# A Macaron layer with gated-delta attention: full block inverses by five repeated products, and output projection and second FFN in halves behind every chunk

**Profile.** The page is one execution under the profiler, slowest core; times in us unless marked ns, Lnnn a source line. Parts: engine busy times, 40 slices in busy tenths (PEclk is TensorE's granted clock), DMA queues, the critical chain, the costliest instruction groups (busy, mean ns, idle before and its releaser), DMA issues.

```text
span 1006.2 us, 29524 instructions; the slowest of 8 cores (987.3 to 1006.2 us)
## 1 busy us (share of the span) xinstructions
PE 737.8 (73%) x11088; PEld 426.6 (42%) x11088; DVE 616.6 (61%) x978; ACT 397.9 (40%) x677; POOL 321.3 (32%) x536
## 2 busy tenths in 40 slices
PE   3683888855376998674778996847799966667776
PEld 3241333322365444244654443437444434664342
DVE  4353654884744898657338887573488866543342
ACT  2253565643233464342334563423245533332221
POOL 3121211422580242427402224274032342821110
PEclk9996998975567998955669999556799985577989
DMA  9877956662230552622125556222265542313652
GB/s 213 123 139 178 271 206 209 107 141 62 32 34 4 159 168 88 188 38 38 14 57 196 169 163 196 51 38 15 86 210 189 165 119 26 38 9 87 199 180 84
DMA packets 154363, 117.89 MB, mean 117 GB/s; under 512 B 111828, under 2 KB 116100, under 8 KB 153062
## 3 DMA queue, kind: packets, MB, share of 16 engines
q1 hardware_dynamic: 152544, 107.24, 38.1%
q0 software_dynamic: 1680, 8.77, 6.8%
HBM read 101.08 MB, written 32.05 MB: 132 GB/s over the span
## 4 chain that ended last, share of the span: by engine, by line
PE 42%; DMA 20%; SPq 16%; issue 8%; DVE 8%; ACT 3%; POOL 2%; DVEq 0%; ACTq 0%; POOLq 0%
PE ps L428 13%; DMA wring<-scr_w 8%; PE ps L373 7%; SPq L1488 7%; DMA scr_r<-R 4%; SPq L1393 3%; PE ps L630 3%; PE ps L525 2%; DMA R<-x 2%; PE ps L532 2%; SPq L1457 2%; DVE xs L890 2%; DVE xtmp L886 1%; DMA rhs<-scr_e 1%; DMA scr_t<-xb 1%
## 5 line engine op out<-in xcount | busy, mean ns | idle before, releaser
L428 PE MATMUL ps<-x2s,wring 128*128 128x512 bf16 x768 | 186.0, 391 | 13.4 <-DMA wring<-scr_w 10.5
L1253 POOL COPY tails<-rawt 128x3 f32<-128x3 f32 x96 | 29.7, 309 | 334.6 <-ACT rawt L1043 334.4
L1043 ACT ACTIVATE rawt<-ps 128x512 f32<-128x512 f32 x96 | 57.2, 596 | 171.1 <-PE ps L428 154.5
L428 PEld LDWEIGHTS ps<-x2s,wring 128*128 128x128 bf16 x768 | 71.9, 100 | 105.6 <-issue 32.0
L784 DVE SCALAR_TENSOR_TENSOR cacc<-rawt,cconvw,cacc 128x512 f32<-128x512 f32 x96 | 75.2, 783 | 27.3 <-ACT cacc L1044 25.8
L630 PE MATMUL ps<-wring,oT 128*128 128x512 bf16 x256 | 67.7, 394 | 25.2 <-DMA wring<-scr_w 23.9
L910 DVE CAST ipb<-ps 128x1024 bf16<-128x1024 f32 x32 | 39.2, 1225 | 74.6 <-PE ps L592 73.2
L786 DVE SCALAR_TENSOR_TENSOR cacc<-rawt,cconvw,cacc 128x512 f32<-128x512 f32 x96 | 75.3, 784 | 10.1
L753 DVE SCALAR_TENSOR_TENSOR R<-ps,R 128x512 f32<-128x512 f32 x64 | 42.9, 685 | 57.9 <-PE ps L375 57.5
L557 PE MATMUL ps<-gam,cselb 16*128 16x64 bf16 x512 | 32.1, 233 | 59.0 <-DVE qs L867 59.0
L1044 ACT ACTIVATE cacc<-ps,cconvb,cconvw 128x512 f32<-128x512 f32 x96 | 74.2, 773 | 0.0
(11 more groups left out here) (136 smaller groups left out, 1817.8 us busy)
## 6 DMA issues: line engine op xcount, KB each, us to landing
wring<-scr_w SPq DMA_DIRECT2D x224, 256.0 KB, 4.0
R<-x SPq DMA_DIRECT2D x16, 512.0 KB, 8.6
scr_r<-R SPq DMA_DIRECT2D x16, 512.0 KB, 6.3
R<-scr_r SPq DMA_DIRECT2D x16, 512.0 KB, 5.3
out<-R SPq DMA_DIRECT2D x16, 512.0 KB, 3.3
scr_x2t<-x2b SPq DMA_DIRECT2D x3, 1024.0 KB, 4.7
x2s<-scr_x2t SPq DMA_DIRECT2D x3, 1024.0 KB, 5.4
scr_w<-wk POOLq DMA_DIRECT2D x4, 512.0 KB, 20.7
```

The costliest lines, as they stand in the source:

```text
L428: mm = e.matmul(m.pp[tile_bank(sl, n)], slot[:, j * 128:(j + 1) * 128], m.x2s[:, j * 512:(j + 1) * 512], start=(j == 0), stop=(j == 7))
L1043: e.activation(raw[:, 3:515], bank, AF.Copy).then_inc(s.cvA, 1)
```

**Starting point.**

| | before |
|---|---|
| time, median of 3 runs | 1010.26 us (1008.79 to 1034.78) |
| profiled execution | 1007.74 us, span of its slowest core 1006.2 us |
| spans of the 8 cores | 987.3 to 1006.2 us |
| mean granted TensorE clock of the cores | 0.803 to 0.822 |
| PE, DVE, ACT, POOL busy (slowest core) | 737.8, 616.6, 397.9, 321.3 us |
| chain that ended last | PE 42%, DMA 20%, SPq 16%, issue 8%, DVE 8% |

**Task.**

```python
def _layernorm(x, axis=-1, eps=1e-5):
    m = jnp.mean(x, axis=axis, keepdims=True)
    v = jnp.var(x, axis=axis, keepdims=True)
    return (x - m) / jnp.sqrt(v + eps)
...
        B, T, D = (2, 2048, 1024)
        H, Kd = (16, 64)
        KS = 4
...
        def _causal_dwconv(x, w, b):
            C = x.shape[-1]
            y = jax.lax.conv_general_dilated(x.transpose(0, 2, 1), w, window_strides=(1,), padding=[(w.shape[-1] - 1, 0)], feature_group_count=C)
            return y.transpose(0, 2, 1) + b

        def _gated_delta_rule(q, k, v, g, beta):
            b, t, h, kd = q.shape
            S0 = jnp.zeros((b, h, kd, kd), q.dtype)

            def step(S, inp):
                q_t, k_t, v_t, g_t, b_t = inp
                Sk = jnp.einsum('bhkv,bhk->bhv', S, k_t)
                delta = jnp.einsum('bhv,bhk->bhkv', v_t, k_t) - jnp.einsum('bhv,bhk->bhkv', Sk, k_t)
                S = jnp.exp(g_t)[..., None, None] * S + b_t[..., None, None] * delta
                o_t = jnp.einsum('bhkv,bhk->bhv', S, q_t)
                return (S, o_t)
            xs = (q.transpose(1, 0, 2, 3), k.transpose(1, 0, 2, 3), v.transpose(1, 0, 2, 3), g.transpose(1, 0, 2), beta.transpose(1, 0, 2))
            _, o = jax.lax.scan(step, S0, xs)
            return o.transpose(1, 0, 2, 3)
...
        q = x @ Wq.T
        k = x @ Wk.T
        v = x @ Wv.T
        q = _causal_dwconv(q, cq_w, cq_b)
        k = _causal_dwconv(k, ck_w, ck_b)
        v = _causal_dwconv(v, cv_w, cv_b)
        g = jax.nn.log_sigmoid(x @ Wg.T)
        beta = jax.nn.sigmoid(x @ Wb.T)
        q = q.reshape(b, t, H, Kd)
        k = k.reshape(b, t, H, Kd)
        v = v.reshape(b, t, H, Kd)
        k = k / jnp.clip(jnp.linalg.norm(k, axis=-1, keepdims=True), 1e-12, None)
        q = q * Kd ** (-0.5)
        o = _gated_delta_rule(q, k, v, g, beta)
        o = o.reshape(b, t, H * Kd)
        return o @ Wo.T
...
        W_real = _unfold_tt(G1_R, G2_R)
        W_imag = _unfold_tt(G1_I, G2_I)
        x_real, x_imag = jnp.split(x, 2, axis=-1)
        out_real = x_real @ W_real.T - x_imag @ W_imag.T + bias_real
        out_imag = x_real @ W_imag.T + x_imag @ W_real.T + bias_imag
        return jnp.concatenate([out_real, out_imag], axis=-1)
...
    # --- layer 0 (macaron) ---
    x = x + 0.5 * _L0_ffn_ref(_layernorm(x, axis=-1), L0_ffn_G1_R, L0_ffn_G2_R, L0_ffn_G1_I, L0_ffn_G2_I, L0_ffn_bias_real, L0_ffn_bias_imag)
    x = x + _L0_attn_ref(_layernorm(x, axis=-1), L0_attn_Wq, L0_attn_Wk, L0_attn_Wv, L0_attn_Wo, L0_attn_Wg, L0_attn_Wb, L0_attn_cq_w, L0_attn_cq_b, L0_attn_ck_w, L0_attn_ck_b, L0_attn_cv_w, L0_attn_cv_b)
    x = x + 0.5 * _L0_ffn_ref(_layernorm(x, axis=-1), L0_ffn_G1_R, L0_ffn_G2_R, L0_ffn_G1_I, L0_ffn_G2_I, L0_ffn_bias_real, L0_ffn_bias_imag)
    return x
```

**Patch.**

- Stage I: P is formed without its transpose, and P is then applied three times, b = y0 + P y0, t = P b, y = b + P t. The identity products are gone: VectorE adds y0 and b as it takes the product out of PSUM. TensorE has 5 x 16 products for a chunk instead of 8 x 16, in five dependent stages instead of four; VectorE has three operations of 512 columns for a chunk instead of one of 1024 and one of 512, ScalarE three of 512 instead of one of 1024 and one of 512.
- The scatter of the block inverses to the tiles of stage I: inverses (x=0) of both units and the transposes (x=1) of the second stay with SyncE, the transposes of the first unit are issued by ScalarE at the end of R.
- The output projection is cut by output columns: half behind every chunk, with four ring slots of weights each (Wo is laid out for that). The second FFN is cut the same way, half behind every chunk, later by one or two chunks.
- The FFN bias is no longer a product of one row in each accumulation; GpSimd adds half of it to the residual tile, after the layernorm.
- In R the decay factor of the queries is made for a pair of heads over all 8 chunks (two products of 512 columns) instead of for a chunk (16 products of 64 columns).

```diff
...
-    o = [("O", ch // 2 - 1, j) for j in range(8)] if ch % 2 == 0 and ch >= 2 else []
-    return b[0] + o[:4] + b[1] + o[4:] + b[2]
+    o = [("O", ch // 2 - 1, 4 * (ch % 2) + j) for j in range(4)] if ch >= 2 else []
+    return b[0] + o + b[1] + b[2]
...
-def pe_ffn_tile(e, m, s, f, i, banks):
-
-    e.wait_ge(s.tpA[2 * f], i + 1)
+def pe_ffn_half(e, m, s, f, i, half, bank):
+
+    for j in range(8):
+        w = ((m.wR, m.wN), (m.wI, m.wR))[half][j // 4]
+        mm = e.matmul(m.pp[bank], m.xTt[i % 2][:, j * 128:(j + 1) * 128],
+                      w[:, (j % 4) * 512:(j % 4) * 512 + 512], start=(j == 0), stop=(j == 7))
+    mm.then_inc(s.ffT[f], 1)
+
+
+def pe_ffn_tile(e, m, s, i):
+    e.wait_ge(s.tpA[0], i + 1)
     for half in range(2):
-        if f == 0 and i >= 2:
+        if i >= 2:
             e.wait_ge(s.ffV[0], 2 * (i - 2) + half + 1)
-        for j in range(8):
-            w = ((m.wR, m.wN), (m.wI, m.wR))[half][j // 4]
-            e.matmul(m.pp[banks[half]], m.xTt[i % 2][:, j * 128:(j + 1) * 128],
-                     w[:, (j % 4) * 512:(j % 4) * 512 + 512], start=(j == 0), stop=False)
-        e.matmul(m.pp[banks[half]], m.c_ones[0:1, :], m.c_fbias[0:1, half * 512:(half + 1) * 512],
-                 start=False, stop=True).then_inc(s.ffT[f], 1)
+        pe_ffn_half(e, m, s, 0, i, half, 2 * (i % 2) + half)
...
-        for pa in range(8):
-            for x in range(2):
-                mm = e.matmul(m.pp[2 + b][:, pa * 64:pa * 64 + 64], m.c_selb[64:80, pa * 128:pa * 128 + 128],
-                              m.gam[x][64:80, chl * 64:chl * 64 + 64], start=(x == 0), stop=(x == 1))
+        for x in range(2):
+            mm = e.matmul(qb, m.c_selb[64:80, i * 128:i * 128 + 128], m.gam[x][64:80, :],
+                          start=(x == 0), stop=(x == 1))
...
 def pe_inverse(e, m, s, sl):
 
-    e.wait_ge(s.mA, done(M_A, SLAB * (sl + 1)))
-    e.wait_ge(s.mV, done(M_V, SLAB * (sl + 1)))
-    e.wait_ge(s.rA, done(R_A, SLAB * (sl + 1)))
-    e.wait_ge(s.rV, done(R_V, SLAB * (sl + 1)))
-    iT, iB = s.iT, s.iB
-    for k in range(SLAB + 3):
-        ch = SLAB * sl + k
-        if k < SLAB:
+    c0, c1 = SLAB * sl, SLAB * (sl + 1)
+    iT = s.iT
+    for k in range(SLAB + 4):
+        ch = c0 + k
+        if ch < c1:
             if k % UCH == 0:
-                e.wait_ge(s.tL[k // UCH], 256 * (sl + 1))
+                e.wait_ge(s.tL[k // UCH][0], 128 * (sl + 1))
             e.wait_ge(s.mo, ch + 1)
             if k > 0:
                 e.wait_ge(s.iP, ch)
             x0, mt = m.inv(ch, XB), m.mat(ch, 0)
             for h in range(H):
-                e.matmul(hs(m.pp[0], h), hm(mt, h), hs(x0, h), start=True, stop=True)
-                mm = e.matmul(hs(m.pp[1], h), hs(x0, h), hm(mt, h), start=True, stop=True)
+                mm = e.matmul(hs(m.pp[0], h), hm(mt, h), hs(x0, h), start=True, stop=True)
             mm.then_inc(iT[0], 1)
         ch -= 1
-        if 0 <= k - 1 < SLAB:
+        if c0 <= ch < c1:
+            if ch % UCH == 0:
+                e.wait_ge(s.tL[(ch - c0) // UCH][1], 128 * (sl + 1))
             e.wait_ge(s.iP, ch + 1)
-            if k > 1:
-                e.wait_ge(iB, ch)
-            p, y0 = m.ipp[ch % 2], m.inv(ch, YB)
+            if ch > c0:
+                e.wait_ge(s.iB, ch)
+            p, y0 = m.ipp[ch % 4], m.inv(ch, YB)
             for h in range(H):
-                r0 = 64 * (h % 2)
-                e.matmul(hs(m.pp[2], h), hs(p[:, 512:1024], h), hs(p[:, 0:512], h), start=True, stop=True)
-                e.matmul(hs(m.pp[3], h), m.c_i64d[r0:r0 + 64, :], hs(y0, h), start=True, stop=False)
-                mm = e.matmul(hs(m.pp[3], h), hs(p[:, 0:512], h), hs(y0, h), start=False, stop=True)
+                mm = e.matmul(hs(m.pp[1], h), hs(p, h), hs(y0, h), start=True, stop=True)
             mm.then_inc(iT[1], 1)
         ch -= 1
-        if 0 <= k - 2 < SLAB:
-            e.wait_ge(iB, ch + 1)
-            if k > 2:
-                e.wait_ge(s.iY, ch)
-            pb = m.ipb[ch % 2]
+        if c0 <= ch < c1:
+            e.wait_ge(s.iB, ch + 1)
+            if ch > c0:
+                e.wait_ge(s.iS, ch)
+            p, b = m.ipp[ch % 4], m.ipb[ch % 4]
             for h in range(H):
-                r0 = 64 * (h % 2)
-                e.matmul(hs(m.pp[4], h), m.c_i64d[r0:r0 + 64, :], hs(pb[:, 512:1024], h),
-                         start=True, stop=False)
-                mm = e.matmul(hs(m.pp[4], h), hs(pb[:, 0:512], h), hs(pb[:, 512:1024], h),
-                              start=False, stop=True)
+                mm = e.matmul(hs(m.pp[2], h), hs(p, h), hs(b, h), start=True, stop=True)
             mm.then_inc(iT[2], 1)
         ch -= 1
-        if 0 <= k - 3 < SLAB:
+        if c0 <= ch < c1:
+            e.wait_ge(s.iS, ch + 1)
+            if ch > c0:
+                e.wait_ge(s.iQ, ch)
+            p, x = m.ipp[ch % 4], m.ipt[ch % 2]
+            for h in range(H):
+                mm = e.matmul(hs(m.pp[3], h), hs(p, h), hs(x, h), start=True, stop=True)
+            mm.then_inc(iT[3], 1)
+        ch -= 1
+        if c0 <= ch < c1:
             e.wait_ge(s.iY, ch + 1)
             e.wait_ge(s.rP, ch + 1)
-            if k > 3:
+            if ch > c0:
                 e.wait_ge(s.iW, ch)
+            else:
+                e.wait_ge(s.rV, done(R_V, c1))
             ks, y = m.unit(m.ks, ch), m.inv(ch, YB)
             for h in range(H):
-                mm = e.matmul(hs(m.pp[5], h), hs(ks, h), hs(y, h), start=True, stop=True)
-            mm.then_inc(iT[3], 1)
-
-
-def pe_wo(e, m, s, p, part):
-
-    if part == 0:
-        e.wait_ge(s.dA, done(D_A, 2 * p + 2))
-        if p >= 2:
-            e.wait_ge(s.ffV[1], 2 * (p - 1))
-    for j in range(4 * part, 4 * part + 4):
-        g = USE_AT["O", p, j]
+                mm = e.matmul(hs(m.pp[4], h), hs(ks, h), hs(y, h), start=True, stop=True)
+            mm.then_inc(iT[4], 1)
+
+
+def pe_wo(e, m, s, p, half):
+
+    e.wait_ge(s.dA, done(D_A, 2 * p + 2))
+    if p >= 2:
+        e.wait_ge(s.ffV[1], 2 * (p - 2) + half + 1)
+    for j in range(8):
+        g = USE_AT["O", p, 4 * half + j // 2]
         slot = m.wring[g % RING]
-        e.wait_ge(s.wl[g % RING], 16 * (g // RING + 1))
-        for half in range(2):
-            mm = e.matmul(m.pp[3 + half], m.oT[p % 2][:, j * 128:(j + 1) * 128],
-                          slot[:, half * 512:half * 512 + 512], start=(j == 0), stop=(j == 7))
-        mm.then_inc(s.woT, 1)
-
-
-def pe_behind(e, m, s, ch, part):
+        if j % 2 == 0:
+            e.wait_ge(s.wl[g % RING], 16 * (g // RING + 1))
+        mm = e.matmul(m.pp[3 + half], m.oT[p % 2][:, j * 128:(j + 1) * 128],
+                      slot[:, (j % 2) * 512:(j % 2) * 512 + 512], start=(j == 0), stop=(j == 7))
+        if j % 2 == 1:
+            mm.then_inc(s.woT, 1)
+
+
+def pe_behind(e, m, s, ch):
 
 
     p = ch // 2 - 1
-    if ch % 2 == 0:
-        if p - 1 >= 0 and part == 0:
-            pe_transpose_tile(e, m, s, 2, p - 1, (5,))
-        if 0 <= p < NTT:
-            pe_wo(e, m, s, p, part)
-    elif p - 1 >= 0 and part == 1:
-        e.wait_ge(s.woV, 2 * min(p + 1, NTT))
-        e.wait_ge(s.ffV[1], 2 * (p - 1))
-        pe_ffn_tile(e, m, s, 1, p - 1, (3, 4))
+    if ch % 2 == 1 and 0 <= p - 1 < NTT:
+        pe_transpose_tile(e, m, s, 2, p - 1, (5,))
+    if 0 <= p < NTT:
+        pe_wo(e, m, s, p, ch % 2)
+
+
+def pe_ffn_behind(e, m, s, ch):
+
+    i, half = (ch // 2 - 3, 1) if ch % 2 == 0 else (ch // 2 - 2, 0)
+    if 0 <= i < NTT:
+        e.wait_ge(s.tpA[2], i + 1)
+        if i + 1 < NTT:
+            e.wait_ge(s.woV, 2 * (i + 1) + half + 1)
+        else:
+            e.wait_ge(s.ffV[1], 2 * (i - 1) + half + 1)
+        pe_ffn_half(e, m, s, 1, i, half, 3 + half)
...
-        pe_behind(e, m, s, ch, 0)
+        pe_behind(e, m, s, ch)
         if nx < NSLAB:
             pe_projection(e, m, s, nx, n + 1)
-        pe_behind(e, m, s, ch, 1)
+        pe_ffn_behind(e, m, s, ch)
...
+    e.wait_ge(s.ffT[f], 2 * i + half + 1)
+    e.wait_ge(s.bias[f], i + 1)
+    e.scalar_tensor_tensor(r[:, cols], m.pp[bank], 0.5, r[:, cols], ALU.mult,
+                           ALU.add).then_inc(s.ffV[f], 1)
...
 def dve_inverse(e, m, s, sl):
-    for k in range(1, SLAB + 2):
-        ch = SLAB * sl + k - 1
-        if k - 1 < SLAB:
+    c0, c1 = SLAB * sl, SLAB * (sl + 1)
+    for k in range(1, SLAB + 3):
+        ch = c0 + k - 1
+        if ch < c1:
             e.wait_ge(s.iT[1], ch + 1)
-            if ch >= 2:
-                e.wait_ge(s.iT[2], ch - 1)
-            e.tensor_copy(m.ipb[ch % 2][:], m.ps[:, 1024:2048]).then_inc(s.iB, 1)
-        ch -= 1
-        if k >= 2:
-            e.wait_ge(s.iT[2], ch + 1)
-            e.tensor_mul(gv(m.inv(ch, YB)), gv(m.pp[4]), m.col(ch, 2)).then_inc(s.iY, 1)
+            if k > 4:
+                e.wait_ge(s.iQ, ch - 3)
+            e.tensor_add(m.ipb[ch % 4][:], m.pp[1], m.inv(ch, YB)).then_inc(s.iB, 1)
+        ch -= 2
+        if c0 <= ch < c1:
```

(186 more changed lines are left out.)

87 lines of the change are left out of this document (42 added, 45 removed).

**Estimate beforehand.** TensorE was taken to bound stage I by its products and stage D by its load and halts for weights. Gains of 25 + 18 + 8 = 51 us, about 10 kept back, gave 1010 - 41 = 969 us, 945 to 991 in 8 of 10 cases.

**After the run.**

| | before | after |
|---|---|---|
| time, median | 1009.52 us | 969.72 us (968.55 to 973.2, 4 runs) |
| profiled execution | 1007.74 us | 970.43 us |
| span of its slowest core | 1006.2 us | 968.7 us |
| mean granted TensorE clock of the cores | 0.803 to 0.822 | 0.769 to 0.793 |
| PE, DVE, ACT, POOL busy (slowest core) | 737.8, 616.6, 397.9, 321.3 us | 689.3, 646.9, 402.3, 402.7 us |

A forecast was written before the change was run, and what follows sets the result against it.

The forecast's parts named there:

- three gains: Stage I with its dump 25 us, stage D's waits for weights 18 us, bias rows left out 8 us; sum 51 us.
- discount of 10 us: Whole kernel: waits that TensorE's load hides now and a lower granted clock keep about 10 us of the gain.
- Full inverses: Stage I: 80 products instead of 128 make a step 2.8 us instead of 4.5 us; 4.3 us a slab saved.
- fifth stage: Stage I: the fifth dependent stage gives back about 2.5 us of the 6.8 us that four full steps save.
- TensorE sets the pace: Stage I: VectorE waits 19.5 us over a slab for TensorE's products; one chunk follows another after 4.5 us.
- The scatter shared with ScalarE: Second unit's dump, issued behind sixteen scatters of the first: with eight of these gone, 2 us gained.
- GpSimd's end would set it: Second unit's dump: with eight scatters gone, GpSimd's own end sets its issue; counted as 2 us.
- Halves behind every chunk: Stage D: with four slots behind every chunk the ring keeps ahead; 18 of 23.9 us of weight waits saved.
- The bias on GpSimd: Chain and part of the front: leaving out 64 bias rows of about 0.22 us each gains 8 of 14 us.
- GpSimd's additions run beside the matmuls, with slack: Bias additions moved to GpSimd: they run beside TensorE's matmuls with slack; no cost counted in the sum.
- The rival that I had written down: Stage I a bare latency chain, GpSimd's additions slowing VectorE and the front: 1028 us; slower by over 2%: 0.04.

**Why the time came out as predicted, and which terms did not.**

I had forecast 969 us from a sum of three gains, less a discount of 10 us for new waits and a lower clock. The total is 969.7 us, but every term was off, and the errors cancelled: that the number came out is luck. The main cause of the measured outcome is that two changes gain about 30 us each, on different stretches (the new stages R and I, and the output projection and FFN in halves), and a third, the bias on GpSimd, takes about 15 us of it back in the chains of stage D by slowing VectorE. With the bias left as row products on TensorE the same kernel took 950.0 us (0.9386 of before, interval 0.934 to 0.9431), against 969.7 us (0.9626, interval 0.9581 to 0.9671) with the additions on GpSimd.

**Full inverses (forecast 17 us, measured about 31).** The step was that a chunk costs 80 products instead of 128, so 2.8 us instead of 4.5, with VectorE's 2.1 us underneath and a fifth stage to pay. The direction was right; the term was mis-sized, and "TensorE sets the pace" held for part of the step only. The 17 us are four slabs of 4.3 us. With these stages alone put into the kernel before, the time was 0.9689 of it (interval 0.9626 to 0.9752); the scatter and R's new decay factors were in that kernel too. From the last issue of the scatter to the chain's first product a slab took 19.4 us where it had taken 27.0, 7.6 us less instead of the 4.3 us of my sum. Steps from one chunk's last product to the next took about 4.1 us in the middle of the stage, and they take 2.1 to 2.2 us now. My sum divided the old step by its 128 products, as if TensorE had been at work all through it. But in slab 1, where I had read the 4.5 us, it was busy for only 1.96 us of the 4 from 500 to 504 us at a granted clock of 1.00, and for 17.3 us of the 26 from 490 to 516 us; the rest of the time it stood still. In the new step 16 products in a row take 0.43 us at a granted clock of 0.50, so 80 take 2.15 us (an estimate from these rows), where my sum had 2.8 us. VectorE's three operations of 0.69 us make 2.1 us, no longer under TensorE's work but level with it, and in the last chunks the chain runs through them. Four steps of 2.0 us less make 8 us, so the fifth stage gave back less than 1 us of the 2.5 us that I charged for it (an estimate: 8 less the measured 7.6). A higher clock wasn't the help: TensorE was busy for 66% of the stage at a granted clock of 0.745 before, and for 58% of it at 0.616 after (medians over the cores, four slabs). These are the two windows, before and then after: us, busy time of PE, PEld, DVE, ACT and POOL with the number of instructions, granted clock, DMA share, GB/s.

```profile
490.00:516.00 26.00, 17.31 (x672) 16.29 (x672) 10.42 (x12) 8.28 (x11) 0.00 (x0) 0.66 0.02 4
```

```profile
489.00:505.00 16.00, 11.63 (x384) 10.57 (x384) 11.01 (x17) 8.06 (x14) 0.36 (x1) 0.61 0.01 3
```

VectorE's work in the stage stayed at 11 us, and the stage was 26 us long around it and is 16 us now. What TensorE waited for in each of the old stage's pauses is not settled.

**The scatter shared with ScalarE (forecast 8 us, measured none).** I took it that the second unit's dump stood behind sixteen scatters of the first. But GpSimd had ended its block inverses only 46.1 us after the start of the stage M, and the dump was issued at 46.8 us; with eight issues gone these were 45.8 and 45.9 us (medians over cores and slabs). The step where I said that GpSimd's end would set it was right; the 2 us a slab that I gave it were not there. With all sixteen back on SyncE the changed kernel took 968.2 us against 969.7 us.

**Halves behind every chunk (forecast 18 us, measured about 28).** The ring of six slots did keep ahead once four slots were wanted at a time. With the halves alone put into the kernel before, TensorE's idle time in front of the output projection fell from 25.2 us to 1.9 us and the ratio was 0.9712 (interval 0.9664 to 0.976); the last chain, with no projections woven in, fell from 91.7 to 77.6 us, the middle two by 6.6 and 6.8 us and the first by 1.1 us. The four sum to 28.6 us less. The term was mis-sized in two ways: I took 6 us off the 23.9 us for other waits, and only 1.9 us of waiting was left there; and some 5 us more were gained. That the even spread of work over the chunks also keeps the engines from waiting for each other at the crowded ones is my reading of these 5 us, and no run shows it.

**The bias on GpSimd (forecast a gain of 8 us, measured a loss of 14 to 20, 15 of it in the chains).** This is the step that failed: "GpSimd's additions run beside the matmuls, with slack" looked at TensorE only. The neighbour that matters is VectorE. An addition of 1024 columns takes GpSimd 2.1 us, and a step of VectorE that reads two tensors from SBUF and starts meanwhile ends only after it. GpSimd and then VectorE, kernel after, from 538 to 545 us (start us, us, engine, line):

```profile
540.10 2.13 POOL L1264 TENSOR_TENSOR R<-R,cfbias 128x1024 f32<-128x1024 f32 x1
...
543.63 1.04 POOL L1369 TENSOR_TENSOR Sm<-Sm,cols 128x512 f32<-128x512 f32 x1
```

```profile
539.58 0.69 DVE L745 BATCH_NORM_STATS2 lnst<-R 128x6 f32<-128x512 f32 x1
540.19 2.58 DVE L809 SCALAR_TENSOR_TENSOR cacc<-rawt,cconvw,cacc 128x512 f32<-128x512 f32 x1
542.87 0.75 DVE L811 SCALAR_TENSOR_TENSOR cacc<-rawt,cconvw,cacc 128x512 f32<-128x512 f32 x1
543.73 1.49 DVE L813 SCALAR_TENSOR_TENSOR kq<-rawt,cconvw,cacc 128x512 bf16<-128x512 f32 x1
```

L809 starts 0.09 us behind the addition and ends at 542.77 us, 0.54 us after it ended; L811, the same kind of step with nothing beside it, takes 0.75 us; L813 starts behind another GpSimd operation on tensors and again ends after it. The Trainium skill, "SBUF — State Buffer", section "Who interferes with whom", says that a VectorE instruction with two SBUF inputs contends with a GpSimd instruction that reads SBUF, and that one with at most one SBUF input, outside the two-port modes, doesn't. By the first half the trace agrees: 2.58 us instead of 0.75. By the second half it agrees too: the 27 layernorm statistics (one SBUF input) that started while an addition ran on the slowest core took 679 ns on average, and the 28 beside nothing on GpSimd 688 ns.

On all eight cores 80 convolution steps started while an addition ran, and every one of them ended 0.54 to 0.55 us after the addition did. Over the convolution steps of the three chains with projections woven in, the time above 0.75 us a step sums to 7.5, 11.7 and 12.0 us in the three slabs, against 4.9, 3.8 and 3.5 us with the bias as products (medians of the cores). The differences of 2.6, 7.9 and 8.5 us come near what those chains lost, 3.4, 7.2 and 7.4 us: VectorE sets their pace. In the second chain it was busy for 96.0 of 114.2 us with the additions and for 88.1 of 107.0 us with the products, while TensorE's busy time stayed at 95.7 and 96.2 us. An addition of the same size on a tile that nobody waits for cost nearly as much: 965.9 us, against 955.45 us with no addition and no bias, at the same granted clock in the second chain (0.936 and 0.937). So it is the execution beside VectorE, and not a wait for its result. And what it replaced had been free, where I had counted 8 us: without any bias the four chains took 392.3 us and with the 64 row products 391.6 us.

**The discount (10 us for new waits and a lower clock).** It was worked out from no row; it met part of GpSimd's loss by chance. Its reason, a lower granted clock where TensorE idles less, came out the other way round. TensorE was busy for 71% of the span where it had been for 73%, and its mean granted clock fell from 0.803 to 0.822 over the cores to 0.769 to 0.793. In the last chain, where its busy share rose from 75% to 80%, the clock rose from 0.885 to 0.950. What the clock cost in all was not measured. The rival that I had written down named a VectorE-bound stage I and a VectorE slowed by GpSimd; the first came true in the last chunks of the stage and without harm, and the second came true in the chains.

Left open: the front is 7 us longer (159.4 against 152.5 us). With the bias as products it is 153.9 us, but with no additions and no products 158.7 us, and with the addition that nobody waits for 158.8 us, so the execution of GpSimd's additions adds nothing there that shows. About 5.5 us of the 19.7 us between the bias as products and on GpSimd lie here and stay unexplained. The granted clock in the front was 0.905 before, 0.876 with the products, and 0.843, 0.815 and 0.843 in the three kernels near 159 us; which of the two follows the other wasn't tried, and single cores spread by up to 14 us within one run. The stage M is 1.4 us longer in each slab, in every kernel with the new stage R; the wait at the head of R now asks for all chunks of M instead of all but one, but this wasn't tried by itself.

**What to carry to other kernels.**

Before moving elementwise work to an idle GpSimd, look at what VectorE does at that time: steps of VectorE with two SBUF inputs that start beside a GpSimd operation which reads SBUF end only after it, and where VectorE sets the pace nearly all of that is paid. A short row product on TensorE for a bias was free here, even with TensorE busy for some 70% of the time. Spreading a burst of weight loads over the chunks so that the ring holds it, and replacing identity products by sums in the copies that have to be made anyway (with the rest of the new stages R and I), each gave 3%. What a product costs is read from products in a row, and not from a step divided by their number. And when a forecast total is met, check the terms: this one was met with two gains forecast too small, one that did not exist and a loss taken for a gain.
